# Model-width tiles of 96 partitions in place of 128 zero-padded ones, in a two-layer vision tower

**Profiler page.** One profiled execution on the slowest core, in us unless ns is written; L12 is line 12 of the kernel. 1 busy time (PEld: TensorE's weight loads), 2 busy tenths in 40 slices (PEclk: granted clock), 3 DMA queues, 4 the chain that ended last, 5 costly groups with the idle time before them and its releaser, 6 DMA issues.

```text
span 679.9 us, 11536 instructions
## 1 busy us (share of the span) xinstructions
PE 563.3 (83%) x4066; PEld 466.0 (69%) x4067; DVE 262.7 (39%) x728; ACT 197.1 (29%) x433; POOL 171.1 (25%) x226
## 2 busy tenths in 40 slices
PE   2598999998778999989758799999999688889840
PEld 1495686887536999989715567577999437788840
DVE  5985425541420222222244645653544511222222
ACT  1011223223202434334304611323122304465520
POOL 6934404410051000010081252062000061222023
PEclk9766969997678989999969999899999788899895
DMA  9947910000010444554036000000000012777412
GB/s 218 252 200 227 314 50 1 0 1 1 0 39 24 121 127 106 148 144 110 24 100 158 1 1 1 1 1 1 2 1 2 0 48 67 204 197 209 117 48 61
DMA packets 23047, 56.55 MB, mean 83 GB/s; under 512 B 4424, under 2 KB 13737, under 8 KB 21897
## 3 DMA queue, kind: packets, MB, share of 16 engines
q0 software_dynamic: 7264, 32.17, 17.9%
q1 hardware_dynamic: 13872, 20.43, 9.9%
q10 hardware_dynamic: 1881, 3.54, 2.0%
HBM read 47.26 MB, written 9.18 MB: 83 GB/s over the span
## 4 chain that ended last, share of the span: by engine, by line
PE 70%; DVE 9%; issue 8%; DMA 7%; POOL 3%; ACT 2%; POOLq 0%; SPq 0%; DVEq 0%; ACTq 0%
PE PS L1252 15%; PE PS L1040 8%; PE PS L1261 5%; POOL yg L375 3%; PE PS L1376 3%; DMA wd<-in_wd 3%; PE PS L1064 2%; DMA bx<-xs 2%; PE PS L1322 2%; PE PS L1119 2%; PE PS L1455 2%; PE PS L1177 2%; PE PS L1350 2%; PE PS L1422 2%; PE PS L1164 2%
## 5 line engine op out<-in xcount | busy, mean ns | idle before, releaser
L1252 PE MATMUL PS<-bxT,wgu 128*128 128x112 f32 x1152 | 143.4, 286 | 17.2 <-issue 12.0
L1252 PEld LDWEIGHTS PS<-bxT,wgu 128*128 128x128 f32 x1152 | 139.8, 201 | 22.0 <-issue 21.9
L861 DVE TENSOR_TENSOR hT<-sg,PS 128x112 f32<-128x112 f32 x144 | 39.1, 271 | 160.4 <-ACT sg L543 160.4
L1040 PE MATMUL PS<-headsel,identb 128*128 128x504 bf16 x280 | 76.2, 438 | 27.8 <-DMA yg<-xs,slot 13.0
L1040 PEld LDWEIGHTS PS<-headsel,identb 128*128 128x128 bf16 x280 | 29.9, 110 | 71.7 <-issue 36.8
L543 ACT ACTIVATE sg<-PS 128x112 f32<-128x112 f32 x144 | 38.0, 264 | 113.1 <-PE PS L1252 113.1
L1261 PE MATMUL PS<-wd,hT 128*112 128x192 f32 x288 | 53.1, 329 | 0.0
L369 POOL DMA_DIRECT2D wgu<-in_wgu x18 | 9.4, 524 | 147.8 <-PE PS L1261 147.8
L1261 PEld LDWEIGHTS PS<-wd,hT 128*112 128x112 f32 x288 | 44.5, 176 | 1.5
L1064 PE MATMUL PS<-wc,xw 120*96 120x193 f32 x96 | 25.6, 437 | 21.1 <-DVE wc L640 21.0
L543 ACT ACT_TABLE_LOAD x33 | 42.3, 1283 | 0.6
(11 more groups left out here) (251 smaller groups left out, 926.1 us busy)
## 6 DMA issues: line engine op xcount, KB each, us to landing
wgu<-in_wgu POOLq DMA_DIRECT2D x8, 1152.0 KB, 7.9
wgu<-in_wgu POOLq DMA_DIRECT2D x16, 576.0 KB, 5.2
wd<-in_wd POOLq DMA_DIRECT2D x8, 576.0 KB, 8.8
wd<-in_wd POOLq DMA_DIRECT2D x16, 288.0 KB, 5.6
xs<-zero SPq DMA_DIRECT2D x10, 384.0 KB, 4.1
w<-in_w SPq DMA_DIRECT2D x8, 450.0 KB, 15.0
bx<-xs SPq DMA_DIRECT2D x37, 84.0 KB, 1.9
xs<-yo SPq DMA_DIRECT2D x33, 84.0 KB, 1.7
```

Source lines behind the costliest of these rows:

```text
L861: nc.vector.tensor_tensor(hT[:, c, :], sg[:, c, :], PS[:, GUB[c], BS:2 * BS], ALU.mult)\
L1040: mm(PS[:, bank, 0:7 * GT], identb[:, :], headsel[:, 0:7, :], start=True, stop=True)
L1252: last = mm(PS[:, GUB[c], u * BS:(u + 1) * BS], WGU[L][:, r, k, o:o + 128], bxT[:, k, :], start=(k == 0), stop=(k == 1))
```

**Timings so far.**

| | before |
|---|---|
| median of the runs | 681.93 us |
| profiled execution, its own time | 681.58 us |
| span of its profile | 679.9 us |
| PE busy | 563.3 us (83%) |
| PE weight load busy | 466.0 us (69%) |
| DVE / ACT / POOL busy | 262.7 / 197.1 / 171.1 us |
| mean granted TensorE clock | 0.887 of full |

**Reference program.**

```python
def reference(...):
    h = tok(x, ln_gamma, ln_beta, w, b)                         # 16 x 36 x 192
    h = h + attn_relpos(layernorm(h), w_qkv, tables, w_proj)    # 12 heads of 16
    h = h + moe(layernorm(h), router_w, Wg, Wu, Wd)             # 8 experts, top 2, hidden 768
    h = h + random_features(layernorm(h), w_inp, w_out, omega)  # 12 heads, cumulative sums
    h = h + block(h, w_qkv, w_out, w_router, w_gate_up, w_down) # 12 q / 3 kv heads of 64; 16 experts, top 2, hidden 384
    return h

def moe_ffn(x2d, w_router, w_gate_up, w_down):
    ...
    for e in range(E):
        gu = x2d @ w_gate_up[e]
        gate, up = jnp.split(gu, 2, axis=-1)
        h = jax.nn.silu(gate) * up
        out = out + combine[:, e:e + 1] * (h @ w_down[e])
```

**Patch.** The tiles that hold the width get 96 partitions, the zeroing and the waits for it go, and the slices of the matmuls' operands cover 96 rows. The weight ring `wgu0` keeps its 128 partitions, and its products read rows 0 to 95. GpSimd's input step of the random-feature stage works on 96 partitions. The tiles wC1, wV1, wO1, wQ2, wV2, wA, wV0, fT, r_qz, r_k and r_aT shrink in the same way as the four shown. The columns of every matmul, the number of matmuls and all transfers stay as they are.

```diff
-        xnT = sb("xnT", [128, 2, TOK])
+        xnT = sb("xnT", [HB, 2, TOK])
...
-        bxT = sb("bxT", [128, 2, BS])
-        rw0 = sb("rw0", [128, 2, E0])
-        rw1 = sb("rw1", [128, 2, E1])
+        bxT = sb("bxT", [HB, 2, BS])
+        rw0 = sb("rw0", [HB, 2, E0])
+        rw1 = sb("rw1", [HB, 2, E1])
...
-            for t in (xnT, wA, wV0):
-                nc.gpsimd.memset(t[HB:128], 0.0).then_inc(sem("pads"), 1)
...
-            for t in (rw0, rw1, bxT, wgu0, wC1, wV1, wO1, wQ2, wV2):
-                nc.gpsimd.memset(t[HB:128], 0.0).then_inc(sem("pads"), 1)
...
-            pool.wait_ge(sem("pads"), 12)
...
-            nc.gpsimd.memset(fT[HB:128, :, :], 0.0).then_inc(sem("pads"), 1)
-            nc.gpsimd.memset(r_aT[HB:128, :, :], 0.0).then_inc(sem("pads"), 1)
-            pool.wait_ge(sem("pads"), 14)
...
-                        r_qz[:, par, i, :, :], fT[:, i, bass.ts(g, GT)].unsqueeze(1).to_broadcast([128, 6, GT]),
-                        blk6.unsqueeze(2).to_broadcast([128, 6, GT]), ALU.mult).then_inc(sem("r_in"), 1)
+                        r_qz[:, par, i, :, :], fT[:, i, bass.ts(g, GT)].unsqueeze(1).to_broadcast([HB, 6, GT]),
+                        blk6[0:HB].unsqueeze(2).to_broadcast([HB, 6, GT]), ALU.mult).then_inc(sem("r_in"), 1)
...
-            pe.wait_ge(sem("pads"), 3)
...
-                pe.wait_ge(sem("pads"), 12)
...
-                                                  WGU[L][:, r, k, o:o + 128], bxT[:, k, :],
+                                                  WGU[L][0:HB, r, k, o:o + 128], bxT[:, k, :],
...
-            pe.wait_ge(sem("pads"), 14)
```

More of the change, by code:

```diff
@@ L113, in tower @@
         bias = sb("bias", [RT, 3, DIM])
-        wC1 = sb("wC1", [128, 2, 4 * HB])
+        wC1 = sb("wC1", [HB, 2, 4 * HB])
         wF1 = sb("wF1", [HB, HB])
-        wV1 = sb("wV1", [128, 2, DIM])
-        wO1 = sb("wO1", [128, 2, DIM])
-        wQ2 = sb("wQ2", [128, 2, BT * 128])
+        wV1 = sb("wV1", [HB, 2, DIM])
+        wO1 = sb("wO1", [HB, 2, DIM])
+        wQ2 = sb("wQ2", [HB, 2, BT * 128])
         swap = sb("swap", [128, 128])
-        wV2 = sb("wV2", [128, 2, KVH * QD])
+        wV2 = sb("wV2", [HB, 2, KVH * QD])
         wO2 = sb("wO2", [128, 6, DIM])
-        bxT = sb("bxT", [128, 2, BS])
-        rw0 = sb("rw0", [128, 2, E0])
-        rw1 = sb("rw1", [128, 2, E1])
+        bxT = sb("bxT", [HB, 2, BS])
+        rw0 = sb("rw0", [HB, 2, E0])
+        rw1 = sb("rw1", [HB, 2, E1])
         tri = sb("tri", [RT, RT], bf16)
@@ L143, in stage_sb @@
             return stack.enter_context(nc.sbuf_tensor(name, shape, dt))
-        wA = sb("wA", [128, 2, NJ * 2 * 128])
-        wV0 = sb("wV0", [128, 2, DIM])
+        wA = sb("wA", [HB, 2, NJ * 2 * 128])
+        wV0 = sb("wV0", [HB, 2, DIM])
         wP0 = sb("wP0", [64, NJ, DIM])
@@ L190, in tower @@
         kmax = stage_sb(r_stack, "kmax", [GT, NG])
-        fT = stage_sb(r_stack, "fT", [128, 4, TOK])
+        fT = stage_sb(r_stack, "fT", [HB, 4, TOK])
         vr = stage_sb(r_stack, "vr", [GT, NG, NH, HD + 1])
-        r_qz = stage_sb(r_stack, "r_qz", [128, 2, 2, 6, GT])
-        r_k = stage_sb(r_stack, "r_k", [128, 2, 2, GT])
+        r_qz = stage_sb(r_stack, "r_qz", [HB, 2, 2, 6, GT])
+        r_k = stage_sb(r_stack, "r_k", [HB, 2, 2, GT])
         r_p = stage_sb(r_stack, "r_p", [GT, 2, NH, GT])
@@ L197, in tower @@
         r_a = stage_sb(r_stack, "r_a", [GT, NH, HD])
-        r_aT = stage_sb(r_stack, "r_aT", [128, 2, TOK])
+        r_aT = stage_sb(r_stack, "r_aT", [HB, 2, TOK])
         r_stack.close()
```

**After the run.** Slower: a run takes 3.7% more time than it did.

The changed kernel takes 708.85 us (median of 10 runs, 701.81 to 719.24) against 680.26 us (10 runs, 676.72 to 685.74): ratio 1.0374, 95% interval 1.0325 to 1.0423; the medians lie 28.6 us apart. Each ratio with an interval compares only executions within 1.5% of the fastest of their kernel, while the medians take all of them.

The account below looks back on a forecast made before the run. The prediction took TensorE to bound every stage the change touches, GpSimd not. Longer low clock in experts (11 and 8 us), random-feature loop (8 us) and first attention (5 us) summed to +32 us: 714 us, range 678 to 790.

Parts of the forecast that it names:

- The zeroing on GpSimd brings nothing when it goes: GpSimd's removed zeroing: GpSimd only waits longer for other engines, as for ScalarE's fT; direct gain under 1 us.
- A product's time follows its columns, not its rows: TensorE matmuls the change touches: columns stay, so cutting rows gains nothing in their time.
- Rows count for the clock, zeros included: TensorE's granted clock: activity counted by rows, so 96-row products should climb back later after each dip.
- Experts: 11 us for two restarts of the clock in layer 0, and 8 us in layer 1: Expert blocks: 11 us more for two restarts in layer 0, about 8 us for four shorter ones in layer 1.
- The random-feature loop: 8 us: Random-feature loop: perhaps a quarter of its 33 us of PE work at half clock, 8 us more.
- The first attention's projections and the start of its loop: 5 us: First attention's projections and the start of its loop: 5 us more, with 96-row products.
- The total: 714 us: Whole kernel: the terms together add 32 us, giving 714 us; slower by over 1% had chance 0.62.
- The other side, 681 us: Clock threshold lies below what 96 rows give, every stage keeps its clock: 681 us; within 1% had chance 0.33.

**Why the prediction was right, and where its sum was not.**

The kernel became slower by 28.6 us (ratio 1.0374, 1.0325 to 1.0423), because TensorE's granted clock stayed at 1.2 GHz longer: products that contract 96 rows instead of 128 bring it back up later after a pause, or, in the random-feature loop, not at all. The old kernel with all its zeroing and waits, in which only the operands of the width's products were cut to 96 rows, took 717.06 us against 684.88 us and showed the same loop at 0.50; so neither the tiles nor the missing work on GpSimd have a part in it that could be seen.

- *The zeroing on GpSimd brings nothing when it goes.* Right. GpSimd's busy time fell from 171.1 to 155.7 us, and it waited 28.8 us in place of 27.7 us for ScalarE in the random-feature stage. The first product with the attention weights started at 74.07 us, before at 74.20 us.
- *A product's time follows its columns, not its rows.* Right. 48 gate and up matmuls at full clock take 5.34 us with 128 rows and 5.35 us with 96; four matmuls of the random-feature loop's score product take 3.12 us at half clock with either. The Trainium skill, "TensorE: Matmul & The Clock Gate", section "Part 2: What happens when you issue a matmul", has a matmul as a stream of the moving operand's columns; the pair of 5.34 and 5.35 us agrees.
- *Rows count for the clock, zeros included.* Right. This was read from a 64-row projection that stayed at 0.50 though busy for 11.83 of 11.90 us, next to a 128-row block that came up inside itself. The run that sliced the operands confirms it: the 32 rows that it cut held only zeros. It is also seen block by block: in eight traces the expert blocks of layer 0 that met a low clock had it for 3.4 us with 128 or 112 rows (six blocks) and for 10.2 to 13.7 us with 96 (ten blocks). The Trainium skill, "TensorE: Matmul & The Clock Gate", section "Part 1: The HAM clock gate", puts the clock down to how busy the engine has recently been, with half clock as the idle state. Half clock after a pause is seen here too; but a loop that was busy for 49.53 of 50.00 us stayed at 0.50, so busy time alone does not decide, and the measurement goes before the page.
- *Experts: 11 us for two restarts of the clock in layer 0, and 8 us in layer 1.* Near in layer 0, and by luck; too much in layer 1. The profile has 12.1 us and 4.0 us more, and with all zeroing kept and only the operands sliced to 96 rows it was 6.9 and 3.9 us. A restart was counted as 3.4 us in the gate and up products and 2 us in the down products; the one that both profiles have cost 2.1 and 1.0 us more (9.38 and 2.91 us in place of 7.24 and 1.95 us). The changed kernel's profile then had three such blocks in place of two. With 96 rows in the gate and up products alone the kernel was slower by 0.81% (0.33 to 1.28%), about 5.5 us, and the medians lay 7.5 us apart.
- *The random-feature loop: 8 us.* This is the term of the sum that was mis-sized. It cost 24.5 us in the profile: the loop took 60.9 us in place of 36.4 us. I let it spend a quarter of its work at half clock; it spent all. The step behind the number was that the loop would fall from time to time and climb back. In fact the clock is already low when the loop begins, from 3.29 us of waiting for GpSimd that both kernels have; the 128-row loop is back at 2.4 GHz by its second set of products (in another trace by its third), the 96-row loop never, and the 60.9 us were found a second time with the old tiles and only the operands sliced. With extra 128-row matmuls in that pause the clock did not fall: the same 96-row loop ran at 1.00 for 33 us on end and took 36.1 us, and the kernel 696.19 us.
- *The first attention's projections and the start of its loop: 5 us.* Not seen. The stages up to the first expert block were 1.9 us shorter in the profile, and the attention's loop began at 107.6 us as before. The value products, during which the clock had to come up, took 8.09 us in place of 7.05 us, but in other traces 7.73 us with 128 rows and 7.27 us with 96. Three traces with the same code up to the first expert block reach it at 209.4, 212.3 and 214.5 us, so single traces cannot settle a term of this size.
- *The total: 714 us.* The sum of 32 us stands beside a measured 28.6 us in the medians and 36.9 us in the profile. It came near because too small a loop was offset by terms that did not arise, and since the median run is shorter than the profiled one; the size of the total is better than its parts.
- *The other side, 681 us.* It supposed that every stage keeps its clock with 96 rows. That is half true: the loop holds it once it is up (33 us at 1.00) and does not bring it back, and neither did the 96-row products in any of the ten expert blocks. It is no rule for 96 rows as such: the value products of the first attention (192 columns) did bring it back, at 104.2 us, after 5.9 us of nothing but such products.

The parts do not have to add up to the whole: whether the clock falls in a given pause differs from run to run. With 96 rows in the scores alone the kernel took from 685.56 to 702.85 us.

**What to carry to other kernels.**

Rows of zeros that pad a contraction to 128 cost TensorE no time here (5.34 us against 5.35 us for 48 matmuls) and can be worth several per cent, since they keep its clock up; before taking them away, look at the granted clock behind each pause of the stage and not only at busy time. A stage that is busy throughout and stands at 0.50 may have lost its clock at its start: matmuls of 128 rows and many columns that fill the pause ahead of it can keep the clock for the whole stage (60.9 us to 36.1 us here). Restore the full rows first in the products that follow a pause; with the loop's score and output products back at 128 rows and all else at 96, the loop took 36.3 us.

**What the runs showed of the hardware that was not expected.**

- Raising and holding differ much: the loop of 96-row products stayed at 0.50 for all of its 60.9 us when it began low, and at 1.00 for 33 of its 36.1 us when it began high.
- Full rows do not suffice by themselves. In the kernel before, 72 products of 128 rows but only 48 columns were busy for 12.87 of 12.90 us, and from 89.6 us on the clock stood at half. The changed kernel's value products of 96 rows and 192 columns, in the second line, raised it:

```profile
86.70:99.60 12.90, 12.87 (x73) 12.90 (x74) 1.50 (x9) 2.81 (x3) 0.00 (x0) 0.61 0.12 38
...
99.70:106.70 7.00, 6.92 (x29) 5.13 (x27) 4.55 (x8) 2.33 (x8) 5.70 (x8) 0.68 0.00 1
```

- With 112 rows the typical execution was that of the old kernel (ratio 1.0023, 0.9965 to 1.0080), yet five of twelve took 694.17 to 705.42 us at a mean clock of 0.850 to 0.867, against 673.40 to 688.54 us for the old kernel beside them. What sets these five apart is not known.
